# Experts' part: both norm halves in a row, and the low half of the transposed rows one sum sooner

## The edit

In the body of a chunk on VectorE, stage 5 of the norm (it normalises the second half of the rows and forms the lengths) runs right after stage 4, after sum 11, instead of after sum 12. `lows` runs after sum 15 instead of after sum 16. The stages, the sums and their waits are themselves unchanged.

```diff
         gate_at = (4, 5, 6, 7, 8, 9, 10, 12, 13, 14, 15, 16, 17)
-        norm_at = (7, 8, 9, 10, 11, 12)
+        norm_at = (7, 8, 9, 10, 11)
 
         def body(i, u, chunk, n, ahead):
             dve.wait_ge(gates_ready, n + 1)
@@
                 if ahead >= 2 and m in norm_at:
                     norm(dve, n + 2, u, norm_at.index(m))
-                if ahead >= 2 and m == 16:
+                if ahead >= 2 and m == norm_at[-1]:
+                    norm(dve, n + 2, u, 5)
+                if ahead >= 2 and m == 15:
                     lows(n + 2, u)
```

## The computation

```python
x = x + attn(layernorm(x))                       # attention, projected by Wo, plus bo
xn = layernorm(x)
logits = (xn / |xn|) @ (centroids / |centroids|).T + xn @ w_route.T
gates = softmax over the two highest of 8 logits, 0 elsewhere
h = gelu(xn @ w1[e] + b1[e])                     # for each of the 8 experts, 256 -> 128
out = sum over e of gates[e] * (h @ w2[e] + b2[e])
x = x + out
```

## Where the time went without the edit

| what | value |
|---|---|
| time, median of 3 runs | 1644.94 us (1644.3 to 1644.98) |
| the profiled execution's own time, its span | 1644.18 us, 1642.4 us |
| TensorE (PE) busy over the span | 1585.9 us (97%) |
| ScalarE (ACT), GpSimd (POOL), VectorE (DVE) busy | 1309.0 us (80%), 799.1 us (49%), 760.9 us (46%) |
| granted TensorE clock, mean | 0.994 |
| a chunk of the experts' part, first products of expert 0 to the next chunk's | 1300.11 to 1329.92 us |
| L1628 and L1634 of stage 5, from their start to the next sum's | 1323.93 to 1324.65 us |
| a second-product sum on VectorE (L1936), mean of one of its two instructions | 474 ns |

### Its profile

One profiled execution on the slowest core, in us unless ns is written; L12 is line 12 of the kernel. 1 busy time (PEld: TensorE's weight loads), 2 busy tenths in 40 slices (PEclk: granted clock), 3 DMA queues, 4 the chain that ended last, 5 costly groups with the idle time before them and its releaser, 6 DMA issues. The chain is left out here.

```text
span 1642.4 us, 32034 instructions
## 1 busy us (share of the span) xinstructions
PE 1585.9 (97%) x11815; PEld 856.4 (52%) x11815; DVE 760.9 (46%) x1788; ACT 1309.0 (80%) x1543; POOL 799.1 (49%) x644
## 2 busy tenths in 40 slices
PE   6899999999999999999999999999999999999998
PEld 5543433343333333333433333333588888888887
DVE  7532432334233333333211313133388787887887
ACT  6589999899898999989899999998755555465563
POOL 4653545446445464444542432435455655555552
PEclk9899999999999999999999999999999999999999
DMA  6996574746647366572847726610111212112100
GB/s 234 295 198 169 116 126 130 138 98 113 131 139 136 88 122 124 144 112 91 135 101 165 110 37 136 90 33 8 58 40 46 69 38 75 40 38 77 38 24 31
DMA packets 82749, 167.97 MB, mean 102 GB/s; under 512 B 10588, under 2 KB 39428, under 8 KB 74948
## 3 DMA queue, kind: packets, MB, share of 16 engines
q1 hardware_dynamic: 82628, 166.35, 45.1%
HBM read 99.20 MB, written 67.11 MB: 101 GB/s over the span
## 5 line engine op out<-in xcount | busy, mean ns | idle before, releaser
L921 ACT ACTIVATE b_probs<-bank 128x1024 f32<-128x1024 f32 x1088 | 1009.2, 1116 | 87.5 <-PE bank L744 85.0
L1001 POOL TENSOR_TENSOR b_probs<-b_probs,b_tri 128x512 f32<-128x512 f32 (+1 forms) x320 | 340.6, 1079 | 560.3 <-ACT b_probs L921 560.2
L764 PE MATMUL bank<-b_probs,b_v 128*32 128x512 f32 (+3 forms) x5120 | 582.8, 541 | 14.3 <-POOL b_probs L1001 10.5
L744 PE MATMUL bank<-b_q,b_k 48*128 48x512 f32 (+3 forms) x2560 | 434.7, 420 | 11.0 <-DMA b_v<-v_dram 6.9
L744 PEld LDWEIGHTS bank<-b_q,b_k 48*128 48x128 f32 x2560 | 204.4, 185 | 401.6 <-ACT b_probs L921 246.4
L1894 POOL TENSOR_TENSOR c_hid<-c_hid,c_hid 128x512 fp32r<-128x512 f32 x128 | 165.4, 1293 | 184.0 <-ACT c_hid L1858 183.4
L1855 ACT ACTIVATE c_hid<-bank,c_b 128x512 f32<-128x512 f32 x128 | 88.3, 690 | 187.8 <-PE bank L1740 184.9
L1936 DVE SCALAR_TENSOR_TENSOR c_acc<-bank,c_gates,c_acc 128x256 f32<-128x256 f32 x448 | 191.7, 474 | 68.4 <-PE bank L1773 68.0
L764 PEld LDWEIGHTS bank<-b_probs,b_v 128*32 128x32 f32 x5120 | 110.7, 108 | 203.7 <-issue 149.6
L1251 DVE STREAM_TRANSPOSE b_o<-bank 128x512 f32<-128x512 f32 x64 | 45.9, 717 | 353.5 <-PE bank L764 353.5
L1773 PE MATMUL bank<-c_w,c_hid 128*128 128x256 f32 x1536 | 209.5, 285 | 0.1
(11 more groups left out here) (140 smaller groups left out, 1153.1 us busy)
## 6 DMA issues: line engine op xcount, KB each, us to landing
parts_dram<-a_parts SPq DMA_DIRECT2D x64, 512.0 KB, 7.9
b_q<-parts_dram SPq DMA_DIRECT2D x90, 256.0 KB, 8.6
b_k<-parts_dram SPq DMA_DIRECT2D x90, 256.0 KB, 18.8
v_dram<-a_v SPq DMA_DIRECT2D x16, 1024.0 KB, 5.0
b_v<-v_dram SPq DMA_DIRECT2D x15, 1024.0 KB, 24.8
a_x<-x SPq DMA_DIRECT2D x16, 512.0 KB, 3.9
att_dram<-b_on SPq DMA_DIRECT2D x256, 32.0 KB, 1.7
c_att_sb<-att_dram SPq DMA_DIRECT2D x16, 512.0 KB, 4.5
```

The source lines that it names most:

```text
L744: mm = pe.matmul(scores_slot(m)[:, side, part.columns], k_sb[g % 2][of, pair, part.keys], q_sb[g % 2][of, pair, part.tokens], start=True, ...
L764: mm = pe.matmul(bank[2 * HD * j:2 * HD * (j + 1), 6 + half[chunk], part.queries], v_heads[g % 2][:, part.kb, j, :], probs[(2 * n + j // 2 ...
L921: nc.scalar.activation(probs[m % PB][:], scores_slot(m), ACT.Exp, scale=1.0 / HD).then_inc(probs_ready, 1)
L1001: nc.gpsimd.tensor_tensor(of, of, tri_sb[:].unsqueeze(2).to_broadcast([P, 2, len(steps[n].masked), P]), ALU.mult).then_inc(probs_masked, 1)
```

## Timing with the edit

Change in run time: +1.4%.

The changed kernel takes 1668.17 us (median of 5 runs, 1665.27 to 1670.86) against 1644.94 us before: 1.0139 times as long, with a 95% interval of 1.0126 to 1.0153, or 23 us more. The profiled execution took 1665.27 us, its span is 1663.4 us, and the granted clock is 0.994 as before. Over the first 1150 us TensorE's busy time differs by 1.2 us between the two traces; the loss lies in the experts' part. From the start of the first `lows` of the loop body to the start of the fourteenth are 13 chunks: 388.2 us before (1209.0 to 1597.2), 408.2 us after (1208.7 to 1616.9), which is 29.86 and 31.40 us a chunk.

A forecast was written before the change was run, and what follows sets the result against it. TensorE was taken to bound the experts' part; two sums made later, less the waits removed, put each of 14 chunks 0.86 us later, 12 us on 1644.9: 1657 us predicted, range 1650 to 1662.

The forecast's parts named there:

- TensorE bounds the part, and sums hold its banks: Experts' part: TensorE bounds it at about 29.8 us a chunk; VectorE's sums free the three PSUM banks for its second products.
- It takes 0.72 us, so sum 12 starts near 1323.13: Norm's stage 5, now ahead of sum 12, takes 0.72 us; sum 12 starts near 1323.13 in place of 1322.41.
- the end of sum 16: Chunk's end: with the 1.2 us low half ahead of it, sum 16 ends near 1329.85 instead of 1328.56.
- The most it can bring is 10.3 us: Experts' part, 14 chunks: removing TensorE's two waits, 5.6 and 4.7 us, brings at most 10.3 us, some 0.73 a chunk.
- The way to the other side: Second products needn't wait for sums 12 and 16; both waits go, 1634.6 us; faster by over 0.2% given 0.06.

## Afterwards

### Why the prediction was wrong in size

The forecast was 12 us more, 0.86 us in each of 14 chunks; the changed kernel took 23 us more. The main cause of the 23 us: both moves make VectorE form a sum late, TensorE needs that sum's PSUM bank at that moment, and the first sum is made later still because the last of four normalisations runs beside a GpSimd operation and takes 1.37 us in place of 0.41. That operation is a `tensor_tensor` of 128x512 (L1894, here called the low product: it forms the low half of an expert's hidden values). Of the 23 us the overlap makes 14 to 15 us: with the low product held until the normalisation was done, the changed kernel was 8.0 us slower than before in place of 23.2, and its chunks were 1.02 us shorter (30.38 against 31.40 us). The kernel before had an overlap of its own, though. With the low product held in it too, it took 1635.0 us, and against that the two moves cost 16.5 us (1651.5 us with them). So the order of the sums is no small part: what share the overlap has depends on which kernel one starts from.

- **TensorE bounds the part, and sums hold its banks.** Right. It was said that TensorE's second products would wait for two of VectorE's sums, 12 and 16, whose PSUM banks they take, and that both old waits (for the normalised rows and for the low half of the transposed rows) would go. The trace after shows just that: 21.6 us of waiting for sum 12 and 12.7 us for sum 16, and none for the normalised rows or their low half. The bank mechanism was tested by its two halves: with only stage 5 of the norm moved the kernel took 14.9 us more, and sum 12 was the only new wait; with only the low half moved it took 6.6 us more, and sum 16 was the only new wait.
- **"It takes 0.72 us, so sum 12 starts near 1323.13".** This is the step that failed: the time that stage 5 (the second half of the normalisation) takes ahead of sum 12. The duration was taken from where stage 5 stood before, from 1323.93, just as GpSimd's low product ended (1322.67 to 1323.95). Moved ahead of sum 12, its last normalisation fell upon that product. It took 0.96 us more (1.37 against 0.41), sum 12 came 0.97 us later than said, and TensorE waited 1.49 us in the chunk shown. The hint stood in the same trace before: the product with the exponentials (L1707, 128x32) began inside that GpSimd operation and took 0.81 us, while L1713, the same operation at the same size with nothing of GpSimd's beside it, takes 0.18. In the kernel before, with the low product held, L1707 took 0.18 us too.
- **How good the sum was without that.** In the changed kernel with the low product held, the second half of expert 7's second product began 1.40 us after the first half, as the prediction had it (1324.05 - 1322.65), the transposes 2.21 us after that first half against 2.23 predicted, and the wait for sum 12 was 0.54 us. The chunk grew by 0.52 us against the 0.86 foreseen. About 0.2 us of the difference is the end of sum 16: the next chunk's product m=1, which waits for it, began 7.12 us after that first half, predicted 7.30. Another 0.10 us is what an ended wait gives back beyond its length: after a wait the six matmuls of a first product took 1.66 us, without one 1.56. The rest, some 0.06 us, is within what one chunk differs from the mean of 13: the chunk shown grew by 0.58 us. That the sum comes out so near once the overlap is gone doesn't save the forecast of 12 us; the kernel as changed has the overlap.
- **"The most it can bring is 10.3 us".** Too low as a ceiling. It was the sum of the two old waits as the matmuls show them, 5.6 and 4.7 us. A wait of 0.40 us on the matmuls stood for 0.60 us on the weight loads; taking only the waits for the normalised rows away, by holding the low product in the kernel before, gained 8.5 us where the matmuls' waits said 5.6.
- **The way to the other side**, VectorE running ahead so that the sums are no longer waited for (1634.6 us), didn't occur: TensorE waited for each of the two sums in all 14 chunks.

The Trainium skill has a rule for the overlap. SBUF — State Buffer, in "Who interferes with whom", says that VectorE in a two-port mode, or with two SBUF inputs against a GpSimd operation that reads SBUF, shares one port pair with it, and that whichever issues first holds the pair for its whole instruction while the other fully blocks. VectorE: DVE Perf Modes, under "Mode 2×_2P", counts an fp32 `tensor_scalar` from SBUF to SBUF among the operations that use both ports. The case agrees for the 128x512 operation: L1628, an fp32 `tensor_scalar`, and L1707, with two SBUF inputs, were stretched until it ended, and the sums, which read PSUM and one SBUF tensor, kept their 472 to 474 ns in either kernel. It does not agree for GpSimd's square root (L1600, 128x4, two SBUF inputs) as the profile records it, whose spans on GpSimd are rough: that began 0.07 us ahead of the first of the four normalisations, which by the rule would have stood until it ended, and three of them ran through beside it at 0.33 us from one start to the next. That it is a port, and not another thing that the two engines share, no run here shows; that the overlap costs the time, and that its removal brings it back, the runs show.

### What to carry to other kernels

A duration read from a trace belongs to its place: before an instruction is moved, look what the other engines run at the new place, and whether an instruction of the same engine is already stretched there. When work on an in-order engine is moved up, list what now comes later behind it, above all the operations that free buffers for the bottleneck, by the length of the moved work (here 1.23 us of low half in front of sum 16). Idle time in front of the moved work is a loss only if what now stands behind it could have run in that time; here it could not, as with only the norm's stage moved VectorE was idle for 1.25 us at the same point, until TensorE's bias product was done. If work off the critical path on one engine stretches work that is on it, moving the first (here one wait on GpSimd) can bring more than reordering the second: holding the low product in the kernel before gained 8.5 us, and the reordering lost 23.

### What the runs showed of the hardware

- A small VectorE instruction (128x32, 0.17 us) took 0.7 to 0.8 us beside a GpSimd `tensor_tensor` of 128x512, and one of 128x256 (0.41 us) took 1.37; both ended within 0.15 us of GpSimd's end. GpSimd's own time was unchanged (1.28 us). Not every VectorE instruction is stretched so: a `tensor_reduce` (L1709, 128x32 to 128x4), which reads one tensor, kept its 0.17 us beside the next low product.
- Not all GpSimd work does this. Three normalisations ran beside GpSimd's square root (L1600, 128x4, 1.16 us) at 0.33 us from one start to the next. The square root's own record grew, to 1162 ns in the mean against 1007 ns with two normalisations beside it, but GpSimd's next operation started 0.98 us after it in the chunk shown, against 0.97 us before, so it lost no time by it.
- A cast of 128x64 (L1720) went from 0.19 to 0.87 us in the changed kernel, as it came to stand beside the next low product. It lay behind sum 16, and no wait of TensorE's names it.
